# Two layers of cross-attention and FFN: another order of work between the FFN of layer 0 and the attention of layer 1

### Which function is being tuned?

```python
# _layernorm: over the last axis, eps 1e-5, no gain
x = x + _L0_xattn_ref(_layernorm(x), ctx_768, q_w, q_b, kv_w, kv_b, proj_w, proj_b)   # 16 heads of 16
x = x + _L0_ffn_ref(_layernorm(x), w_gate, w_up, w_down)    # FP4 in blocks of 16, silu(gate) * up
x = x + _L1_xattn_ref(_layernorm(x), ctx_768, mask, Wq, Wkv)
x = x + _L1_ffn_ref(_layernorm(x), ternary_weight, bias, act_scale)

def _L1_xattn_ref(x, y, pad_mask, Wq, Wkv):      # x (16, 256, 256), y (16, 256, 192)
    q = (x @ Wq.T).reshape(B, N, H, d).transpose(0, 2, 1, 3)
    k, v = ...                                   # from y @ Wkv.T
    attn = jnp.einsum('bhnd,bhmd->bhnm', q * scale, k)
    attn = jnp.where(pad_mask[:, None, :, None], attn, jnp.float32(-1000000000.0))
    attn = jax.nn.softmax(attn, axis=-1)
    return jnp.einsum('bhnm,bhmd->bhnd', attn, v).transpose(0, 2, 1, 3).reshape(B, N, C)

def _L0_ffn_ref(x, w_gate, w_up, w_down):        # hidden width 704
    h = silu(fp4_linear(x, w_gate)) * fp4_linear(x, w_up)
    return fp4_linear(h, w_down)
```

### What was edited?

Only the order of instructions, of waits and of fillers changes, on five engines. On TensorE batch 0's query is turned between the last gate and the last up product, its product stands between the up product and the down product, and layer 1's score steps 0 and 1 stand around the turning of the last hidden tile, 2 to 5 among the steps of batch 1's late query. ScalarE copies batch 0's turned rows before the last magnitudes, and loads the table of the exponential ahead of the last hidden tile. VectorE computes the statistics of a late tile and its scaling apart, with maxima 0 to 3 between. SyncE loads the first group of maxima before the last parts of batch 1's query, and takes over two of four transfers of ScalarE's queue. 16 fillers become 24 in one place, and of the fillers between score steps 3 and 6 most go.

```diff
@@ tensor
             down(1, 0)
-            gates_ups(1, 1)
+            wait_read(pe, "FT11")
+            gate_or_up("G", 1, 0, 1)
+            gate_or_up("U", 1, 0, 1)
             hidden_t(0, 1)
+            gate_or_up("G", 1, 1, 1)
             query1(0)
+            gate_or_up("U", 1, 1, 1)
             query1_features(0)
             down(0, 1)
-            keep_busy(16)
+            pe.wait_ge(sem("o_bank_read"), 4)
+            keep_busy(24)
+            attend(1, 0)
             hidden_t(1, 1)
+            attend(1, 1)
             down(1, 1)
             late_query(0)
-            pe.wait_ge(sem("o_bank_read"), 4)
+            attend(1, 2)
+            late_query_features(0)
+            attend(1, 3)
             keep_busy(8)
-            late_query_features(0)
-            attend(1, 0)
+            attend(1, 4)
+            scores(1, 0, 5)
+            late_query(1)
+            max_t(1, 0, 0)
             keep_busy(8)
-            late_query(1)
-            attend(1, 1)
             late_query_features(1)
-            attend(1, 2)
-            for n in range(3, 7):
-                keep_busy(8)
-                attend(1, n)
+            keep_busy(8)
+            attend(1, 6)
             attend(1, 7, 20)
@@ sync
             fill_late(0, (1,), 1)
+            load_max(1, 0, 0)
+            sp.wait_ge(sem("q1_hi1"), 2)
+            fill_late(1, (2,), 0)
             wait_read(sp, "q111")
             fill_late(1, (1,), 1)
-            for b in batches:
-                for f in range(NP // GROUP[1]):
-                    load_max(1, b, f)
+            load_max(1, 0, 1)
+            for f in range(NP // GROUP[1]):
+                load_max(1, 1, f)
@@ scalar, late_query_fill
-                for slot in (0, 2):
-                    for j in range(2):
-                        row = j * HROW + slot * D
+                for j in range(2):
+                    row = j * HROW
@@ scalar
-            for c in range(2):
-                silu_of(1, c, 1)
+            silu_of(1, 0, 1)
             hidden(0, 1)
-            magnitudes(slice(0, I))
+            silu_of(1, 1, 1)
             transposed("QX0", 0)
             parts_hi("q", 1, 0)
+            magnitudes(slice(0, I))
+            bring_table(ACT.Exp)
             hidden(1, 1)
-            bring_table(ACT.Exp)
-            for t in range(T):
-                late_query(t)
-                late_query_hi(t)
+            late_query(0)
+            late_query_hi(0)
+            late_query(1)
+            copy_max(1, 0, 0)
+            late_query_hi(1)
             late_query_fill()
-            for n in range(GROUP[1] + 1, 18 + LAG[1]):
+            for n in range(GROUP[1] + 2, 18 + LAG[1]):
                 attend(1, n)
@@ vector
             add_down(1, 0)
+            spread1(0)
             query1(0)
             for c in range(2):
                 hidden(1, c, 1)
-            quantize_hidden(1, 1)
-            parts_lo("q", 1, 0)
+            quantize_hidden(1, 1, lambda: parts_lo("q", 1, 0))
             add_down(0, 1)
+            spread1(1, range(0, 1))
+            maxima(1, 0)
             query1(1, range(0, 1))
+            maxima(1, 1)
+            maxima(1, 2)
             add_down(1, 1)
+            spread1(1, range(1, 2))
+            maxima(1, 3)
             query1(1, range(1, 2))
             late_query_lo(0)
-            maxima(1, 0)
-            maxima(1, 1)
+            maxima(1, 4)
+            maxima(1, 5)
             late_query_lo(1)
-            for n in range(2, 16):
+            for n in range(6, 16):
                 maxima(1, n)
```

More of the change, by code:

```diff
@@ L732, in late_query_fill @@
                 act.wait_ge(sem("q1_hi1"), 2)
-                for slot in (0, 2):
-                    for j in range(2):
-                        row = j * HROW + slot * D
-                        act.dma_start(stack["q"][1][row:row + D, :, P:N], parts["q"][1][:, 0, j, P:N]
-                                      ).then_inc(sem("q1_stack1"), 16)
+                for j in range(2):
+                    row = j * HROW
+                    act.dma_start(stack["q"][1][row:row + D, :, P:N], parts["q"][1][:, 0, j, P:N]
+                                  ).then_inc(sem("q1_stack1"), 16)
             def values_in(l, b):
@@ L1259, in add_down, with spread1 @@
                 read(nc.vector.tensor_tensor(xr[b][:, t, :], bank_of(name)[:, 0:C], xr[b][:, t, :], ALU.add), name)
-            def query1(b, ts=range(T)):
+            def spread1(b, ts=range(T)):
                 for t in ts:
@@ L1265, in query1 @@
                 deviation("Q", xr[b], b, ts)
+            def query1(b, ts=range(T)):
                 factors("Q", b, m_f[b][:, ts[0]:ts[-1] + 1], ts, ts[0] + 1)
```

### Where does the old version spend its time?

How to read it: one execution, slowest core, us unless ns; L and a number is a source line. 1 busy time by engine, 2 the same in 40 slices (tenths; PEclk the granted TensorE clock), 3 DMA queues, 4 the chain that set the end, 5 groups by cost and what they waited for, 6 DMA issues and landing times.

```text
span 179.2 us, 3257 instructions; the slowest of 8 cores (174.1 to 179.2 us)
## 1 busy us (share of the span) xinstructions
PE 140.6 (78%) x1162; PEld 95.0 (53%) x1162; DVE 128.6 (72%) x272; ACT 80.3 (45%) x154; POOL 61.4 (34%) x86
## 2 busy tenths in 40 slices
PE   5798999692689679989997959749898778785512
PEld 5677876470234436776765637538765553342300
DVE  2272858998997854892998887661369989867493
ACT  0212437315949876822523432221520079879300
POOL 8050163959899979800060033012110000001010
PEclk9999999999579999999999999987999999999995
DMA  5872499167000021210000000001202100000011
GB/s 94 225 206 77 103 192 228 23 150 221 2 3 7 0 65 28 58 34 0 0 0 0 0 2 4 0 0 31 57 7 62 27 2 4 2 7 0 2 59 62
DMA packets 14195, 9.14 MB, mean 51 GB/s; under 512 B 3745, under 2 KB 13729, under 8 KB 14178
## 3 DMA queue, kind: packets, MB, share of 16 engines
q1 hardware_dynamic: 11328, 6.56, 15.0%
q10 hardware_dynamic: 2850, 2.36, 5.5%
HBM read 5.18 MB, written 0.52 MB: 32 GB/s over the span
## 4 chain that ended last, share of the span: by engine, by line
PE 31%; issue 22%; DVE 21%; POOL 11%; ACT 8%; DMA 4%; SPq 0%; ACTq 0%; DVEq 0%; POOLq 0%
DVE negmax L1153 10%; PE banks L269 8%; PE banks L235 6%; ACT probs L770 4%; DMA w_kv<-in_L_xattn_kv_b 3%; PE banks L254 3%; PE banks L328 3%; PE banks L464 2%; PE banks L291 2%; PE banks L245 2%; POOL wf L972 2%; POOL w_grid L976 2%; POOL w_quantized L985 2%; POOL wf L958 2%; PE banks L263 2%
## 5 line engine op out<-in xcount | busy, mean ns | idle before, releaser
L1153 DVE TENSOR_REDUCE negmax<-banks 128x2 f32<-128x512 f32 x64 | 40.2, 684 | 6.0 <-PE banks L291 6.0
L770 ACT ACTIVATE probs<-banks 128x512 f32<-128x512 f32 x64 | 34.1, 603 | 10.2 <-PE banks L309 10.0
L464 PE MATMUL banks<-ident 128*128 128x128 f16 x262 | 20.2, 237 | 3.7 <-POOL ident L1014 2.0
L464 PEld LDWEIGHTS banks<-ident 128*128 128x128 f16 x262 | 17.7, 107 | 6.9 <-issue 2.2
L269 PE MATMUL banks<-w_gu,f_qT 128*128 128x352 f32 x64 | 19.8, 462 | 0.7 <-ACT f_qT L686 0.7
L328 PE MATMUL banks<-probs,v_aug 128*32 128x256 f32 x256 | 18.0, 400 | 2.0 <-ACT oT L803 1.0
L291 PE MATMUL banks<-k_stack,q_stack 48*128 48x256 f16 x128 | 13.0, 281 | 6.1 <-ACT probs L770 4.6
L269 PEld LDWEIGHTS banks<-w_gu,f_qT 128*128 128x128 f32 x64 | 11.9, 190 | 7.2 <-ACT f_qT L686 1.2
L309 PE MATMUL banks<-q_stack,k_stack 50*128 50x256 f16 x128 | 12.6, 285 | 2.8 <-DVE negmax L1153 2.1
L941 POOL TENSOR_TENSOR rstd_L<-var_eps_L,minus_half 128x2 f32<-128x2 f32 x2 | 1.4, 696 | 38.5 <-DVE var_eps_L L1074 38.5
L997 POOL TENSOR_TENSOR hq<-h_grid,h_scale 128x704 f32<-128x704 f16 x4 | 5.6, 1408 | 24.5 <-DVE h_grid L76 24.5
(11 more groups left out here) (131 smaller groups left out, 244.7 us busy)
## 6 DMA issues: line engine op xcount, KB each, us to landing
k_stack<-k_parts SPq DMA_DIRECT2D x24, 64.0 KB, 2.6
q_stack<-q_parts SPq DMA_DIRECT2D x16, 64.0 KB, 2.9
nat_gate<-in_L_ffn_w_down SPq DMA_DIRECT2D x1, 704.0 KB, 5.3
nat_gate<-in_L_ffn_w_gate SPq DMA_DIRECT2D x1, 640.0 KB, 4.9
nat_up<-in_L_ffn_w_up ACTq DMA_DIRECT2D x1, 640.0 KB, 6.4
xr<-in_x SPq DMA_DIRECT2D x2, 256.0 KB, 7.2
out<-y SPq DMA_DIRECT2D x4, 128.0 KB, 1.8
w_kv<-in_L_xattn_kv_w ACTq DMA_DIRECT2D x2, 192.0 KB, 9.0
```

What stands on the lines that cost most here:

```text
L464: nc.tensor.matmul(dst[:, 0:P], ident16[:, :], ident16[:, :], start=True, stop=True)
L770: read(nc.scalar.activation(probs[:, h % 8, :], bank_of(name), ACT.Exp, scale=SCALE), name)
L1153: read(nc.vector.tensor_reduce(negmax[l][b][:, :, j, p], bank_of(name).rearrange("p (t k) -> p t k", t=T), AX_X, ALU.max, negate=True), name)
```

### What were the times without the change?

| | us |
| --- | --- |
| median of three executions | 180.88 |
| the three executions | 180.09, 180.88, 184.07 |
| span of the profiled execution, slowest core (core 7) | 179.2 |
| spans of the eight cores | 174.1 to 179.2 |
| TensorE busy | 140.6 (78%) |
| VectorE busy | 128.6 (72%) |
| ScalarE busy | 80.3 (45%) |
| GpSimd busy | 61.4 (34%) |
| row maxima on VectorE, 64 | 40.2, 684 ns each |
| exponentials on ScalarE, 64 | 34.1, 603 ns each |

### Faster or slower?

The edit cost 1.5% of the run time.

| | before | after |
| --- | --- | --- |
| median, us | 181.33 | 183.75 |
| executions, us | 180.09 to 184.07 | 181.95 to 184.09 |
| span of the profiled execution, slowest core, us | 179.2 | 181.8 |
| granted clock, median of the cores of each die | 0.951, 0.955 | 0.920, 0.913 |

The ratio after to before is 1.0151, with a 95% interval of 1.0086 to 1.0215: the change makes the kernel slower by one and a half per cent. The forecast was 178.2 us, with a range up to 180.8. Some executions of any of these kernels are longer, with the cores of one die at a lower clock, so ratios and intervals leave them out (and differ a little from those of the medians), and none is given where too few others are left. The edits touch the programs of four engines; GpSimd's is as before.

The account below looks back on a forecast made before the run. From 115 us the bound was a chain of waits through TensorE's order, then VectorE's row maxima. The ninth pair 2.3 us earlier and perhaps 0.3 of later stalls gave 180.9 - 2.6 = 178.3; likeliest 178.2 us, range 175.4 to 180.8.

Parts of the forecast that it names:

- The forecast of 2.6 us gained: Whole kernel: ninth pair of maxima starts 2.3 us earlier, plus perhaps 0.3 of later stalls; 180.9 - 2.6 = 178.3.
- The moved query product: TensorE, batch 0: ScalarE copies at about 114.5, query product at 115.7 to 117.6, down product ends at 120.4, not 125.2.
- The wait at the first scores: TensorE: first scores wait for batch 0's query stack, whole at about 124.3; last down product near 126.5, 1.2 us earlier.
- The chain from the last down product to the ninth pair of maxima: TensorE to VectorE: eighth pair ends at 140.5, not 143.9; ninth starts at about 142.1, not 144.4, after batch 1's query stack.
- The third and fourth pair of maxima ahead of the last tile's normalization: VectorE: third maximum precedes the last down product's addition, eating most of the gain; four of sixteen pairs finish early.
- a gain of 1.2 us: TensorE: the last down product starts only near 126.5, 1.2 us earlier than before.
- The strongest other way: TensorE waits 2.3 us at first scores, half clock in attention costs 3 to 4 us, about 181.5; no chance of its own.
- its wait of 3.54 us: TensorE before the change: stands still behind batch 0's turned rows, which ScalarE copies only at 118.41.

### Why was the prediction wrong?

The kernel became slower, 183.75 us against 181.33 (ratio 1.0151, interval 1.0086 to 1.0215), where 178.2 was forecast. The main cause: the change opened three new waits of 2 to 2.5 us on TensorE, its granted clock fell to the half level (1.2 GHz) behind them, and the products behind them lie on the path to the end. Fillers in these waits, with nothing else changed, turned the ratio from 1.015 into 0.992 (0.984 to 0.9997). That is still short of the forecast, by a second cost that the clock does not explain: the new order of batch 1's late query (two more pairs of row maxima on VectorE ahead of the last tile's normalization, and copies and transfers moved with them) delays that query even at full clock.

In the terms of one core, from the turning of batch 0's second hidden tile to the end, on cores whose next down product took 2.83 us:

| step | us | cores |
| --- | --- | --- |
| before | 73.9 to 74.1 | 5 |
| query product moved, clock held by fillers | 71.0 | 2 |
| and two score steps among the last FFN steps | 70.1 to 70.4 | 5 |
| and the late query in the changed order | 72.5 to 73.1 | 3 |
| and without the fillers: the change as made | 74.6 and 75.6 | 2 |

The forecast of 2.6 us gained would be 71.4 here. So the late order puts the kernel 1.1 to 1.7 us above it, and the clock a further 1.5 to 3.1.

Point by point:

- **The moved query product was costed rightly.** The copy was expected at 114.5 us, the product from 115.7 to 117.6, the down product's end at 120.4; on the slowest core they came at 114.89, 115.88 to 117.8 and 120.4. With the clock held this part alone gave a ratio of 0.9745 (0.9638 to 0.9852).
- **The wait at the first scores was foreseen, its price not.** The prediction had the query stack whole at 124.3 and the last down product from 126.5; the scores began at 124.18 and the product at 126.23. It then gave the product the 2.83 us of full clock. It took 4.51, behind a wait of 2.49 us. This is the step that failed. The other two waits, 2.49 us ahead of the second late tile and 2.07 ahead of the ninth score step, were not in its sum at all.
- **The chain from the last down product to the ninth pair of maxima was too short, half by the same fault and half by the order.** Expected: the eighth pair done at 140.5, the ninth from 142.1, that is 15.6 us behind the start of that product. Measured: 143.5 and 145.19, 19.0 us behind it, and 18.7 to 19.1 over the eight cores. With the fillers in the three waits it was 16.6 to 17.5, so the half clock makes some 1.6 us of the 3.4 (middle of the cores, 18.9 against 17.3). The rest, some 1.7, stays at full clock. With the late query in the order of before as well it was 14.5 to 14.7.
- **The third and fourth pair of maxima ahead of the last tile's normalization** were seen as eating most of a gain of 1.2 us. This term was too small. With the clock held they and the rest of the late order cost 2.0 to 3.0 us (ratio 0.992 against 0.979): batch 1's second late tile is turned 5.8 us behind the last down product instead of 2.7. The single parts of this order (maxima, low part of the first tile, queue of SyncE) were not tried apart, so which of them costs what stays open.
- **The strongest other way came nearest, with too small a price and no chance of its own.** It named the wait at the first scores and the half clock, but put the fall into the attention and the time at 181.5 us. The trace before bore witness against that: behind its wait of 3.54 us the query product had taken 3.08 us, where it took 1.89 once the wait was gone, and the down product behind it 3.36 instead of 2.75.

Chance had a part in the profiled spans. The down product ahead of the change took 4.4 to 4.5 us on 3 of 8 cores before and on 6 of 8 after, 1.6 us each, and in the other five profiles on 3 to 6. How far it moved the median can't be told from these runs; core against core of the same kind the change costs 0.5 to 2.3 us. Part of the close match of the first times is luck too: the two slowest cores are different ones, and the one after the change was 1.2 us ahead at the turning of batch 0's second hidden tile but then lost 1.7 in that down product.

The Trainium skill, page "TensorE: Matmul & The Clock Gate", section "Part 1: The HAM clock gate", describes the half rate as the default, which activity releases, and says that the number of slow matmuls differs from run to run. The traces agree with the first: 64 fillers in place of a wait left the product behind at 2.83 us instead of 4.51. For the second they show a difference from core to core: with the late query in its old order, six of eight cores with the same wait of 2.5 us ran the product behind it in 4.4 to 4.5 us and two in 2.83.

### What carries over to other kernels?

Price a new wait on TensorE by what runs behind it at 1.2 GHz, not by its own length alone: here a wait of 2.5 us that the forecast had counted cost 1.7 us more in the next product. If the wait can't be closed, fill it to its end (64 fillers stood where 24 had left 2.5 us of waiting; numbers between were not tried here). And look at what a gap filler on the engine that feeds the critical chain stands in front of: an order with two more pairs of maxima ahead of the last tile's normalization, and some transfers and copies moved with them, cost 2.0 to 3.0 us with the clock held.

### What was not expected of the hardware?

- Behind waits of 2.0 to 2.5 us the granted clock fell to the half level on most cores, and not on all. With the late query in its old order and no added fillers, it fell on six cores and not on two after waits of the same 2.5 us, and the six were those whose product ahead of the change had been slow. With the query product alone moved it was the other way round behind a wait of 2.27 us: it fell on all five cores whose earlier product had been fast and on one of the three others. So the earlier product does not tell which core will fall.
- A fall is not seen in the wait itself but in the work behind it: in the stretch of the wait the clock still reads 1.00, and the product 2 us later runs at a mean of 0.63.
- A product that the change did not touch (batch 0's second down product) takes 2.83 us or 4.4 to 4.5 from core to core of one execution, behind a wait of 1.3 us and one of 0.8.
